# Attention and FP4 feed-forward on eight cores: another order for packing, norm, loads and maxima in the projections, and for units and low parts in attention

## The chip, the cores and the metric

One Trainium2 chip, all 8 cores. Each core computes one half (512 rows) of one of four batch elements, and no core waits for another. The metric is the device time in microseconds (us) of the slowest core. Engines: PE is TensorE (PEld its weight loads), DVE VectorE, ACT ScalarE, POOL GpSimd, SP SyncE, which here only issues DMAs.

## The reference

Per batch element, with x of 1024 x 512 and a context of 1601 x 512, all float32:

```
x = x + attention(layernorm(x), ctx)    # 16 heads of 64; q, k, v with biases; softmax over 1601 keys; output product Wo, bo
x = x + ffn(layernorm(x))               # gate, up: 1408 x 512; down: 512 x 1408; silu(gate) * up
```

In the feed-forward part both the weights and the activations of every product are quantised to FP4 and back: blocks of 16 along the last dimension, scale = max|block| / 6, values rounded to the grid 0, 0.5, 1, 1.5, 2, 3, 4, 6. The kernel keeps float32 accuracy by splitting each operand into a high part (the type that PE multiplies) and a low part (the rest): hi x hi + hi x lo + lo x hi, three products of PE for one.

## The kernel before, in words

Four blocks follow one another, with a barrier of all engines after each: `project` (k, v, q, and beside them the packing of the FP4 weights), `attend`, `project_out`, `ffn`. The change touches `Front`, `project` and `attend`.

**Project.** A list `outs` (L253 to L259) gives the outputs in the order in which every engine serves them. Outputs 0 to 31 are k (two halves of 512 features, four column stretches of the context, four blocks of 128 features), 32 to 57 are v (two halves, 13 tiles of keys), from 58 on q (eight blocks, the fourth to eighth of them with the maxima of head 0 between). One output of v or q is 12 products of 128x512. PE writes it to one of six banks (`made`), ACT copies the high part out of the bank, with the bias, into one of four stages (L568, L570; `o_hi`), DVE the low part (L670, L672; `o_lo`, which frees the bank), SP stores the stage to DRAM (L386), and the stage is free when the store has landed (`stored`). All that else has to be done hangs on outputs: `beside[o]` lists splits of the next weights ("w", ACT L544 and DVE L587) and context stretches ("ctx", L549 and L593), the layernorm of x ("norm", at output 48: DVE L600 to L611 with one square root on ACT), and its four transposed tiles ("turn", at outputs 51 to 54: PE L516 to one bank, ACT L581, DVE L683; a turn waits for the low part of the one before). Each engine does what is listed for an output right after its own work for that output.

**Packing.** 19 pieces of the feed-forward weights (11 of 128x1024 of gate and up, 8 of 128x704 of down) are loaded by POOL's queue (L434) to a ring of three. DVE prepares each in seven steps (L624 to L639), which `steps_at[o]` spreads evenly over outputs 4 to 59; POOL then adds and subtracts a rounding constant (L451, L453) and issues the load of three pieces later. The ring of `magic` has two slots.

**First maxima.** Softmax needs for each query the maximum of its scores. It is found ahead: 13 units for each head (L224), 12 of 128x512 and one of four 66-column tails, each into a bank that DVE reduces (L234, L236). The results are joined (L239), transposed on PE ("turn_max"), split in two rows (L662, L664; in attention L1012, L1014) and placed by two small DMAs in rows 96 and 97 of `query_b` (`place_max`, L218), which the scores then subtract. Head 0's units run in `project`. They wait for `key_b` and `query_c` of head 0 and for `clear` (L182 to L198): POOL's constants, the mask row (L195) among them. `clear(0)` stands in POOL's queue ahead of the last piece, 18, and also waits until the last v output is made, because it writes over the context; `clear(1)` comes after all pieces.

**Attend.** 16 heads of 13 tiles, 208 slots. A slot e is: the first item of `beside[e]`, the scores of tile e + 2 (two products, L884 and L885, to a ring of three banks), the weighed values of tile e with the high part (L895), the other items, the product with the low part of an earlier tile (L905). ACT takes the exponential twice (L967 to p_hi, L969 back to the bank), DVE the low part (L1000; it frees the bank). The sum over keys of the high parts is POOL's: one addition for each tile but the first (L821, L825) up to tile `pooled(h)` - 1 = 11; tile 12's sum is an extra product on PE (L904). The items, all using two banks in turn, are the 13 units of the head after next (at most one in a slot, from slot 5 of a head to slot 4 of the next), "turn_max" in slot 6 and "out" in slot 5: 12 small products that bring the finished head into rows (L929 to L932); DVE divides (L1018, L1020) and POOL adds the bias bv (L810). In slot 5 "out", in slot 6 "turn_max" is the first item, and the unit comes behind. Head 1's 13 units all run in slots 0 to 4. SP first loads `key_a` and `val` of head 1, waits for the stores, loads bv, and then for each head in turn the tiles of the head after (L201 `key_b`, L837 `query_c`, L207 `key_a`, ...) and its maxima.

## Time and profile before

| | us |
|---|---|
| median of 3 runs (700.59, 701.05, 757.24) | 701.05 |
| the profiled execution's own time | 697.65 |
| its span, slowest core (core 5 of 8; 686.0 to 695.9) | 695.9 |
| busy in the span: PE / DVE / POOL / ACT | 631.5 / 549.6 / 446.2 / 348.8 |
| project ends, first product of attention | 212.6 |

The span runs from the first to the last instruction of a core; 1.75 us of the execution's time lie around it. Busy times count no issues, waits or branches. In a timeline a line is: start, duration, engine, line of the kernel, operation, output<-inputs, shape, number of instructions, and in brackets how long the engine idled before it and what ended that. A matmul's duration includes the time in which the next is already under way.

### The profile page before, as it was taken

To read this page: it belongs to the slowest core of one execution; us is meant where nothing else is said; L and a number is where in the kernel's file an instruction comes from. 1 tells how busy PE (TensorE), PEld (TensorE's weight loads), DVE (VectorE), ACT (ScalarE), POOL (GpSimd) and SP (SyncE) were. 2 spreads that over 40 slices of the span, in tenths; PEclk is the share of its full clock that TensorE was granted. 3 is DMA by queue.
4 is the path that set the end of the run, shared out by engine and by line. 5 is a ranking of instruction groups with operands and counts; after the bars stand their busy time and mean duration, and the time that the engine had idled before them with its cause. 6 is when DMAs were issued, how large, how long until landed. Compare 5 with 4: busy or idle time off the path is not lost. (4 is left out here: it accounts for less than half of the span.)

```text
span 695.9 us, 9737 instructions; the slowest of 8 cores (686.0 to 695.9 us)
## 1 busy us (share of the span) xinstructions
PE 631.5 (91%) x3151; PEld 520.4 (75%) x3151; DVE 549.6 (79%) x1007; ACT 348.8 (50%) x636; POOL 446.2 (64%) x392
## 2 busy tenths in 40 slices
PE   4899799988697799999999999999998974799997
PEld 4789688867584577777777777777767874799996
DVE  2399899996667788888888998888756989867675
ACT  3443123331215577777777877777874242222221
POOL 2038677734647578877778777777865554865752
...
GB/s 234 226 245 224 338 249 274 331 247 206 220 244 213 177 135 126 141 151 151 150 152 143 128 129 133 130 135 111 69 54 76 1 0 1 0 1 1 2 1 61
DMA packets 63413, 97.62 MB, mean 140 GB/s; under 512 B 6017, under 2 KB 43010, under 8 KB 63362
## 3 DMA queue, kind: packets, MB, share of 16 engines
...
## 5 line engine op out<-in xcount | busy, mean ns | idle before, releaser
L825 POOL TENSOR_TENSOR att_acc<-att_acc,att_p_hi 128x512 f32<-128x512 f32 x157 | 202.0, 1287 | 42.7 <-ACT att_p_hi L967 24.5
L967 ACT ACTIVATE att_p_hi<-att_s_bank 128x512 fp32r<-128x512 f32 x208 | 125.0, 601 | 70.8 <-PE att_s_bank L885 65.6
L1000 DVE TENSOR_TENSOR att_p_lo<-att_s_bank,att_p_hi 128x512 fp32r<-128x512 f32 x208 | 140.1, 674 | 9.7 <-ACT att_s_bank L969 8.8
L234 DVE TENSOR_REDUCE front_pmax<-att_c_bank 128x1 f32<-128x512 f32 x180 | 120.6, 672 | 9.6 <-PE att_c_bank L224 9.6
L969 ACT ACTIVATE att_s_bank<-att_s_bank 128x512 f32<-128x512 f32 x208 | 124.9, 600 | 0.0
L451 POOL TENSOR_TENSOR proj_a<-proj_a,proj_magic 128x1024 f32<-128x1024 f32 (+1 forms) x19 | 39.9, 2101 | 84.3 <-DVE proj_magic L639 84.2
L507 PE MATMUL proj_obank<-front_arena,proj_w_hi 128*128 128x384 f32 (+2 forms) x224 | 60.1, 350 | 9.1 <-DVE front_stage L672 7.7
L507 PE MATMUL proj_obank<-proj_w_hi,front_arena 128*128 128x512 f32 x208 | 68.2, 406 | 0.0
L884 PE MATMUL att_s_bank<-front_arena 128*128 128x512 f32 x143 | 60.6, 424 | 2.7 <-DMA front_arena<-front_nmax_rows 2.5
L885 PE MATMUL att_s_bank<-front_arena 128*128 128x512 f32 x143 | 57.3, 400 | 0.0
L895 PE MATMUL att_o_bank<-att_p_hi,front_arena 128*128 128x512 f32 x143 | 56.8, 397 | 0.0
L905 PE MATMUL att_l_bank<-att_p_lo,front_arena 128*66 128x512 f32 x143 | 55.0, 396 | 0.0
L224 PE MATMUL att_c_bank<-front_arena 128*128 128x512 f32 x120 | 49.3, 411 | 4.8 <-DVE front_nmax_rows L1014 3.3
L507 PEld LDWEIGHTS proj_obank<-front_arena,proj_w_hi 128*128 128x128 f32 x224 | 41.3, 193 | 11.7 <-DVE front_stage L672 5.9
L507 PEld LDWEIGHTS proj_obank<-proj_w_hi,front_arena 128*128 128x128 f32 x208 | 40.1, 193 | 9.6
L507 PE MATMUL proj_obank<-proj_w_lo,front_arena 128*128 128x512 f32 x104 | 42.0, 404 | 0.0
L570 ACT ACTIVATE front_stage<-proj_obank,proj_bk 128x384 fp32r<-128x384 f32 (+2 forms) x32 | 18.7, 593 | 45.5 <-DMA dram_k_parts<-front_stage 45.3
L507 PE MATMUL proj_obank<-front_arena,proj_w_lo 128*128 128x384 f32 (+2 forms) x112 | 38.9, 347 | 0.0
L224 PEld LDWEIGHTS att_c_bank<-front_arena 128*128 128x128 f32 x120 | 22.7, 190 | 21.4 <-DVE front_nmax_rows L1014 7.6
L568 ACT ACTIVATE front_stage<-proj_obank 128x512 fp32r<-128x512 f32 x26 | 15.4, 598 | 45.4 <-PE proj_obank L507 19.1
L884 PEld LDWEIGHTS att_s_bank<-front_arena 128*128 128x128 f32 x143 | 27.6, 193 | 13.0 <-issue 4.5
L1450 POOL TENSOR_TENSOR kept_hidden<-kept_hidden,ffn_magic 128x384 f32<-128x384 f32 (+1 forms) x16 | 15.1, 941 | 34.6 <-DVE ffn_magic L1582 34.6
...
## 6 DMA issues: line engine op xcount, KB each, us to landing
dram_v_parts<-front_stage SPq DMA_DIRECT2D x26, 512.0 KB, 5.2
...
proj_a<-in_w_gate_up POOLq DMA_DIRECT2D x11, 512.0 KB, 7.1
...
dram_q_parts<-front_stage SPq DMA_DIRECT2D x8, 512.0 KB, 3.5
```

Source lines behind the costliest of these rows:

```text
L224: return nc.tensor.matmul(bank[:], tiles.query_c[:, qt * P:(qt + 1) * P], tiles.key_b[:, c * self.WIDE:(c + 1) * self.WIDE], start=True, s ...
L234: return self.nc.vector.tensor_reduce(self.pmax[h % 2][:, qt, c:c + 1], bank[:], AX.X, ALU.max)
L451: nc.gpsimd.tensor_tensor(slot, slot, mag, ALU.add).then_inc(snapped, 1)
L507: last = nc.tensor.matmul(bank[:, 0:n], lhs, rhs, start=(k == 0 and s == v == 0), stop=(k == DK - 1 and s == 1))
L825: nc.gpsimd.tensor_tensor(acc[h % 2][:], acc[h % 2][:], p_hi[e % HI_RING][:].bitcast(F32), ALU.add).then_inc(summed, 1)
L884: nc.tensor.matmul(bank[:], tiles.key_a[:, keys], tiles.query_a[:], start=True, stop=False)
L885: nc.tensor.matmul(bank[:], tiles.key_b[:, keys], tiles.query_b[:], start=False, stop=True).then_inc(scored, 1)
L895: nc.tensor.matmul(o_bank[h % O_RING][:], heads[h % HEAD_RING].val[:, t, 0:2 * DH], p_hi[e % HI_RING][:], start=(t == 0), stop=(t == KT - ...
L905: nc.tensor.matmul(l_bank[0:ROW, :], heads[h % HEAD_RING].val[:, t, DH:DH + ROW], p_lo[e % LO_RING][:], start=(t == 0), stop=(t == KT - 1) ...
L967: nc.scalar.activation(p_hi[e % HI_RING][:], s_bank[e % S_RING][:], ACT.Exp, scale=DH ** -0.5).then_inc(hi_made, 1)
L969: nc.scalar.activation(s_bank[e % S_RING][:], s_bank[e % S_RING][:], ACT.Exp, scale=DH ** -0.5).then_inc(exped, 1)
L1000: nc.vector.tensor_tensor(p_lo[e % LO_RING][:], s_bank[e % S_RING][:], p_hi[e % HI_RING][:].bitcast(F32), ALU.subtract).then_inc(lo_made, 1)
```

## The change

In `project`: packing steps run from output 6 (in effect 8) to 60 instead of 4 to 59, and are shared out by what is left of each output's time after DVE's other work (`DVE_WORK`), none beside weight splits; the norm moves from output 48 to 36, the turns from 51, 52, 53, 54 to 49, 51, 53, 55; POOL's first loads wait for the first low part of the context; SP issues context stretch 2 ahead of wk's second half; `clear(0)` moves ahead of piece 17; five units of head 1 are added after "turn_max", ahead of the last q output; head 0's maxima are placed by POOL's queue; `key_a` and `val` of head 1 are loaded in `project`. In `attend`: `pooled(h)` is 13 instead of 12 for all heads but the last; the unit of slot 6 moves to slot 5; units come first in a slot, "out" and "turn_max" after the scores and the weighed values; in slot 5 DVE does both units and the low parts of three tiles (5, 6, 7) ahead of the division; bv is loaded after head 2's tiles. The feed-forward blocks don't change.

```diff
--- before.py
+++ after.py
@@ -143,7 +143,7 @@
 
 
 
-    RING, STAGES, CLEARS = 3, 4, 10
+    RING, STAGES, CLEARS, EARLY_UNITS = 3, 4, 10, 5
     BLOCKS = 2 * 4 * (FEATS // 2 // P) + 2 * KT + FEATS // P
     CUT, WIDE = 3, BANK
     TAIL = KCOLS - CUT * WIDE
@@ -163,8 +163,8 @@
         self.v_loaded = [m.sem(f"v_loaded{i}") for i in range(self.RING)]
         self.max_placed = [m.sem(f"max_placed{i}") for i in range(self.RING)]
         self.stored = [m.sem(f"stored{i}") for i in range(self.STAGES)]
-        self.first_query, self.queried, self.cleared, self.mask_loaded = (
-            m.sem(n) for n in ("first_query", "queried", "cleared", "mask_loaded"))
+        self.first_query, self.queried, self.cleared, self.mask_loaded, self.first_placed = (
+            m.sem(n) for n in ("first_query", "queried", "cleared", "mask_loaded", "first_placed"))
 
     def context(self, part):
         return self.arena[:, part, :].rearrange("p (k n) -> p k n", k=DK)
@@ -212,10 +212,16 @@
         src = v_parts[half, :, :, at * 2 * DH:(at + 1) * 2 * DH].rearrange("t p d -> p t d")
         sp.dma_start(tiles.val[:, :, 0:2 * DH].bitcast(F32), src).then_inc(self.v_loaded[par], 16)
 
-    def place_max(self, sp, par, tiles, rows):
+    def placed(self, h):
+
+        if h == 0:
+            return self.first_placed, 32
+        return self.max_placed[h % self.RING], 32 * (h // self.RING + (h % self.RING > 0))
+
+    def place_max(self, sp, par, tiles, rows, done):
         for r in range(2):
             row = tiles.query_b[self.MAX_ROW + r:self.MAX_ROW + r + 1, :].bitcast(F32)
-            sp.dma_start(row.rearrange("r (t q) -> r t q", t=XT), rows[:, r, :]).then_inc(self.max_placed[par], 16)
+            sp.dma_start(row.rearrange("r (t q) -> r t q", t=XT), rows[:, r, :]).then_inc(done, 16)
 
     def unit_product(self, bank, tiles, unit):
         qt, c = unit
@@ -252,10 +258,10 @@
 
     outs = [(j, mb, c) for j in (0, 1) for c in range(len(KC)) for mb in range(MB)]
     outs += [(j, t, 0) for j in (2, 3) for t in range(KT)]
-    units = [("max", u, 0) for u in Front.UNITS]
+    units = [("max", u, h) for h, n in ((0, len(Front.UNITS)), (1, Front.EARLY_UNITS)) for u in Front.UNITS[:n]]
     queries = [(j, mb, 0) for j in (4, 5) for mb in range(MB)]
     outs += queries[0:3] + units[0:4] + queries[3:4] + units[4:8] + queries[4:5] + units[8:11] + queries[5:6]
-    outs += units[11:] + queries[6:7] + [("turn_max", 0, 0)] + queries[7:8]
+    outs += units[11:13] + queries[6:7] + [("turn_max", 0, 0)] + units[13:] + queries[7:8]
     NO = len(outs)
     blocks = [o for o in range(NO) if outs[o][0] in range(len(HALVES))]
     first_out = [min(o for o in blocks if outs[o][0] == j) for j in range(len(HALVES))] + [NO]
@@ -268,9 +274,9 @@
     beside[6].append(("w", 1))
     for j in range(2, len(HALVES)):
         beside[first_out[j - 1] + 1].append(("w", j))
-    beside[first_out[3] + 3].append(("norm", 0))
+    beside[first_out[2] + 4].append(("norm", 0))
     for t in range(XT):
-        beside[first_out[3] + 6 + t].append(("turn", t))
+        beside[first_out[3] + 4 + 2 * t].append(("turn", t))
 
 
     PIECES = [("gu", i) for i in range(GU_TILES // 2)] + [("d", i) for i in range(2 * RT)]
@@ -290,9 +296,15 @@
                 packed.d_scale[:, t, half * cols // GROUP:(half + 1) * cols // GROUP])
 
     steps = [(i, k) for i in range(len(PIECES)) for k in range(STEPS)]
-    LEAD, END = 4, first_out[4] + 2
-    steps_at = [steps[len(steps) * (o - LEAD) // (END - LEAD):len(steps) * (o + 1 - LEAD) // (END - LEAD)]
-                if LEAD <= o < END else [] for o in range(NO)]
+    LEAD, END = 6, first_out[4] + 3
+    DVE_WORK = {"ctx": 6, "w": 8, "norm": 18, "turn": 2}
+    share, debt = [0], 0
+    for o in range(NO):
+        spare = (7 if outs[o][0] in (0, 1) else 9) - 2 - sum(DVE_WORK[what] for what, _ in beside[o]) - debt
+        inside = LEAD <= o < END
+        debt = max(0, -spare) if inside else 0
+        share.append(share[-1] + (max(spare, 0) if inside else 0))
+    steps_at = [steps[len(steps) * share[o] // share[-1]:len(steps) * share[o + 1] // share[-1]] for o in range(NO)]
 
     with ExitStack() as ctx:
         m = Memory(nc, ctx, "proj")
@@ -394,16 +406,13 @@
             for n, src in (("k", bk), ("q", bq)):
                 sp.dma_start(bias[n][:], src.rearrange("(m p) -> p m", p=P), allow_slow_non_contiguous=True
                              ).then_inc(b_loaded, 16)
+            load_ctx(2)
             load_w(1)
             sp.dma_start(front.mask_raw[Front.MASK_ROW:Front.MASK_ROW + 1, :], mask).then_inc(front.mask_loaded, 16)
-            load_ctx(2)
             load_ctx(3)
             for o in range(NO):
                 if o in number:
                     store(o)
-                elif outs[o][0] == "turn_max":
-                    sp.wait_ge(o_lo, o + 1)
-                    front.place_max(sp, 0, first, front.nmax_rows[0])
                 if o == first_out[4] - 1:
 
                     sp.wait_ge(made, first_out[4])
@@ -413,6 +422,10 @@
                     front.load_key_a(sp, 0, first, k_parts, 0)
                     front.load_val(sp, 0, first, v_parts, 0)
                     front.load_key_b(sp, 1, front.head(1), k_parts, 1)
+                if outs[o] == queries[4]:
+                    front.load_key_a(sp, 1, front.head(1), k_parts, 1)
+                if outs[o] == queries[6]:
+                    front.load_val(sp, 1, front.head(1), v_parts, 1)
                 if o == first_out[1]:
 
                     sp.wait_ge(ctx_lo, DK * len(KC))
@@ -436,10 +449,11 @@
             for part in range(2):
                 nc.gpsimd.memset(key[part][:, :, KEYS:].bitcast(F32), 0.0).then_inc(padded, 1)
             make_identity(nc, pool, ident, consts)
+            pool.wait_ge(ctx_lo, DK)
             for i in range(A_RING):
                 load(i)
             for i in range(len(PIECES)):
-                if i == len(PIECES) - 1:
+                if i == len(PIECES) - 2:
                     pool.wait_ge(packed_done, i)
                     pool.wait_ge(made, first_out[4])
                     front.clear(pool, 0, first)
@@ -456,6 +470,8 @@
                     load(i + A_RING)
             pool.wait_ge(packed_done, len(PIECES))
             front.clear(pool, 1, front.head(1))
+            pool.wait_ge(o_lo, outs.index(("turn_max", 0, 0)) + 1)
+            front.place_max(pool, 0, first, front.nmax_rows[0], front.first_placed)
 
         @block.tensor
         def _(pe):
@@ -478,10 +494,12 @@
                     pe.wait_ge(o_lo, o - OB + 1)
                     if j == "max":
                         if i == Front.UNITS[0]:
-                            pe.wait_ge(front.kc_loaded[0], 16)
+                            pe.wait_ge(front.kc_loaded[c], 16)
                             pe.wait_ge(front.first_query, 16)
-                            pe.wait_ge(front.cleared, Front.CLEARS)
-                        front.unit_product(obank[o % OB], first, i).then_inc(made, 1)
+                            pe.wait_ge(front.cleared, Front.CLEARS * (c + 1))
+                            if c == 1:
+                                pe.wait_ge(front.queried, 7 * 16)
+                        front.unit_product(obank[o % OB], front.head(c), i).then_inc(made, 1)
                     else:
                         pe.wait_ge(max_joined, 1)
                         nc.tensor.transpose(obank[o % OB][0:XT, 0:P], front.nmax[:], ident[:]).then_inc(made, 1)
@@ -651,7 +669,7 @@
             for o in range(NO):
                 if outs[o][0] == "max":
                     dve.wait_ge(made, o + 1)
-                    front.unit_max(obank[o % OB], 0, outs[o][1]).then_inc(o_lo, 1)
+                    front.unit_max(obank[o % OB], outs[o][2], outs[o][1]).then_inc(o_lo, 1)
                     if outs[o][1] == Front.UNITS[-1]:
                         dve.wait_ge(o_lo, o + 1)
                         front.join_max(0).then_inc(max_joined, 1)
@@ -717,7 +735,7 @@
     ROW = DH + 2
 
     def pooled(h):
-        return KT - 1 if h < HEADS - 1 else KT - 4
+        return KT if h < HEADS - 1 else KT - 4
 
     def summed_by(h, t):
 
@@ -727,9 +745,16 @@
     for h in range(1, HEADS):
         end = (h - 1) * KT + UNITS_END
         for n, u in enumerate(UNITS):
-            plan[end - len(UNITS) + n if h > 1 else n * end // len(UNITS)].append(("max", h, u))
+            if h > 1:
+                at = end - len(UNITS) + n
+                plan[at - 1 if at % KT == TURN_AT else at].append(("max", h, u))
+            elif n >= Front.EARLY_UNITS:
+                plan[(n - Front.EARLY_UNITS) * end // (len(UNITS) - Front.EARLY_UNITS)].append(("max", h, u))
         plan[(h - 1) * KT + TURN_AT].append(("turn_max", h, None))
         plan[h * KT + OUT_AT].append(("out", h - 1, None))
+
+    for items in plan:
+        items.sort(key=lambda item: item[0] != "max")
 
     last_work = [("out", HEADS - 1, None)]
     beside, use = {}, 0
@@ -847,13 +872,10 @@
             def place_max(h):
 
                 sp.wait_ge(c_freed, use_of("turn_max", h) + 1)
-                front.place_max(sp, h % HEAD_RING, heads[h % HEAD_RING], nmax_rows[h % 2])
-
-            front.load_key_a(sp, 1, heads[1], k_parts, 1)
-            load_val(1)
+                front.place_max(sp, h % HEAD_RING, heads[h % HEAD_RING], nmax_rows[h % 2], max_placed[h % HEAD_RING])
+
             for i in range(Front.STAGES):
                 sp.wait_ge(front.stored[i], 16 * len(range(i, Front.BLOCKS, Front.STAGES)))
-            sp.dma_start(bv_all, bv.rearrange("(o n) -> o n", o=1).to_broadcast([P, FEATS])).then_inc(bv_loaded, 16)
             for h in range(1, HEADS):
                 ahead = h + HEAD_RING - 2
                 if ahead < HEADS:
@@ -864,6 +886,9 @@
                     if ahead >= HEAD_RING:
                         sp.wait_ge(lo_weighed, (ahead - HEAD_RING + 1) * KT)
                     load_val(ahead)
+                if h == 1:
+                    sp.dma_start(bv_all, bv.rearrange("(o n) -> o n", o=1).to_broadcast([P, FEATS])
+                                 ).then_inc(bv_loaded, 16)
                 place_max(h)
 
             sp.dma_start(wo_raw[:], wo.rearrange("(k p) n -> p k n", p=P)).then_inc(wo_loaded, 16)
@@ -877,7 +902,7 @@
                 tiles = heads[par]
                 if t == 0:
                     pe.wait_ge(kq_loaded[par], key_a_queries(h))
-                    pe.wait_ge(max_placed[par], 32 * (h // HEAD_RING + 1))
+                    pe.wait_ge(*front.placed(h))
                 if e >= S_RING:
                     pe.wait_ge(lo_made, e - S_RING + 1)
                 bank = s_bank[e % S_RING]
@@ -940,7 +965,7 @@
                 if e == 1:
                     pe.wait_ge(consts, 5)
                 todo = list(beside[e])
-                if todo:
+                if todo and todo[0][1] == "max":
                     shared(*todo.pop(0))
                 if e + AHEAD < TILES:
                     scores(e + AHEAD)
@@ -1007,7 +1032,7 @@
                     front.unit_max(bank, h, what).then_inc(c_freed, 1)
                 elif kind == "turn_max":
                     if h >= 2:
-                        dve.wait_ge(max_placed[(h - 2) % HEAD_RING], 32 * ((h - 2) // HEAD_RING + 1))
+                        dve.wait_ge(*front.placed(h - 2))
                     rows = nmax_rows[h % 2]
                     nc.vector.tensor_copy(rows[:, 0, :].bitcast(F32R), bank[0:XT, 0:P]).then_inc(row_split, 1)
                     dve.wait_ge(row_split, h)
@@ -1030,8 +1055,15 @@
 
             for e in range(TILES):
                 h, t = divmod(e, KT)
-                low(e)
-                for item in beside[e]:
+                if t not in (OUT_AT + 1, OUT_AT + 2):
+                    low(e)
+                todo = list(beside[e])
+                if t == OUT_AT:
+                    for after in (e + 1, e + 2):
+                        if todo and todo[0][1] == "max":
+                            shared(*todo.pop(0))
+                        low(after)
+                for item in todo:
                     shared(*item)
                 if t == UNITS_END - 1 and h + 1 < HEADS:
                     join_max(h + 1)
```

## Rows read from the trace of the kernel before

**Rows 1.** All cores: span and granted clock, the slowest core of eight
```profile
core 5: 695.9 us, clock 0.966
```

**Rows 2.** Windows of core 5: busy time of each engine in chosen stretches
```profile
core 5: us, PE busy (x) PEld busy (x) DVE busy (x) ACT busy (x) POOL busy (x), PEclk, DMA share, GB/s
35.05:161.92 126.87, 116.07 (x548) 101.19 (x547) 118.97 (x191) 38.31 (x57) 79.33 (x47) 0.97 0.83 272
100.00:150.00 50.00, 50.00 (x216) 40.16 (x215) 47.45 (x81) 16.01 (x24) 31.76 (x21) 1.00 0.89 298
161.92:170.43 8.51, 8.51 (x37) 6.73 (x37) 4.33 (x8) 2.18 (x4) 1.07 (x2) 0.84 0.49 182
182.25:190.42 8.17, 2.87 (x13) 2.03 (x11) 6.10 (x6) 3.18 (x3) 7.77 (x10) 0.88 0.93 222
193.95:199.65 5.70, 5.70 (x23) 4.54 (x23) 2.21 (x4) 0.69 (x1) 5.37 (x10) 0.88 1.11 249
...
212.40:225.70 13.30, 11.59 (x38) 7.39 (x38) 10.54 (x18) 8.55 (x15) 12.16 (x20) 0.87 1.00 230
404.27:423.18 18.91, 18.55 (x94) 14.35 (x95) 16.62 (x32) 14.73 (x29) 14.81 (x13) 1.00 0.62 139
```

**Rows 3.** Timeline of PE, key projections: first, worst and last of six stalls
```profile
19.86 0.64 PE L470 MATMUL proj_obank<-front_arena,proj_w_hi 128*128 128x448 f32 x2 [0.92 <-DVE front_arena L647]
...
74.53 0.62 PE L507 MATMUL proj_obank<-front_arena,proj_w_hi 128*128 128x384 f32 x2 [3.77 <-DVE front_stage L672]
...
85.83 0.63 PE L507 MATMUL proj_obank<-front_arena,proj_w_hi 128*128 128x386 f32 x2 [1.12 <-DVE front_stage L672]
```

**Rows 4.** Timeline of PE, from the turns of x to attention's first product
```profile
158.62 1.09 PE L516 MATMUL proj_tbank<-kept_ident,proj_raw 128*128 128x128 f32 x4 [4.00 <-DVE proj_xt_lo L683]
...
190.52 2.05 PE L224 MATMUL proj_obank<-front_arena 128*128 128x512 f32 x4 [5.40 <-POOL front_arena L198]
192.36 0.63 PE L507 MATMUL proj_obank<-proj_xt_hi,proj_w_hi 128*128 128x512 f32 x1
...
196.52 1.10 PE L224 MATMUL proj_obank<-front_arena 128*128 128x512 f32 x4
...
212.61 0.76 PE L884 MATMUL att_s_bank<-front_arena 128*128 128x512 f32 x1 [2.47 <-DMA front_arena<-front_nmax_rows]
```

**Rows 5.** Timeline of PE, attention: head 2's first unit, one steady period
```profile
229.65 0.80 PE L224 MATMUL att_c_bank<-att_key_b,att_query_c 128*128 128x512 f32 x1 [3.97 <-DMA att_query_c<-dram_q_parts]
...
403.52 0.40 PE L905 MATMUL att_l_bank<-att_p_lo,front_arena 128*66 128x512 f32 x1
404.27 0.50 PE L224 MATMUL att_c_bank<-att_key_b,att_query_c 128*128 128x512 f32 x1 [0.36 <-DVE front_nmax_rows L1014]
...
423.18 0.50 PE L224 MATMUL att_c_bank<-front_arena 128*128 128x512 f32 x1 [0.36 <-DVE front_nmax_rows L1014]
```

**Rows 6.** Timeline of DVE, the packing: a slow weight split, piece 17 prepared
```profile
67.96 3.93 DVE L587 TENSOR_TENSOR proj_w_lo<-proj_wraw,proj_w_hi 128x2048 fp32r<-128x2048 f32 x1 [0.63 <-ACT proj_w_hi L544]
...
178.13 0.52 DVE L639 TENSOR_SCALAR proj_magic<-proj_magic 128x704 f32<-128x704 f32 x1
```

**Rows 7.** Timeline of POOL: its first pass over piece 17 of the packing
```profile
178.73 1.71 POOL L451 TENSOR_TENSOR proj_a<-proj_a,proj_magic 128x704 f32<-128x704 f32 x1 [4.72 <-DVE proj_magic L639]
```

**Rows 8.** Timeline of SP's queue: head 0's maxima placed, head 2's query_c loaded
```profile
209.30 1.34 SPq L218 DMA_DIRECT2D front_arena<-front_nmax_rows  x2
...
216.88 2.35 SPq L837 DMA_DIRECT2D att_query_c<-dram_q_parts  x1
```

**Rows 9.** Lines L195 (mask row) and L434 (POOL's loads): duration ns min/median/max
```profile
L195 POOL TENSOR_SCALAR front_arena<-front_mask_raw x2: 1528/2350/3171, 185.5 to 197.1; 1x1601 fp32r<-1x1601 uint8 x2
...
L434 POOL DMA_DIRECT2D proj_a<-in_w_gate_up x11: 722/722/906, 2.2 to 103.2; - x11
```

**Rows 10.** POOL's groups by form, whole kernel: its sums of the weights
```profile
L825 POOL TENSOR_TENSOR att_acc<-att_acc,att_p_hi 128x512 f32<-128x512 f32 x157 | 202.0, 1287 | 42.7 <-ACT att_p_hi L967 24.5
```

**Rows 11.** DMA issues of the page: packing loads, KB each, median us to landing
```profile
proj_a<-in_w_gate_up POOLq DMA_DIRECT2D x11, 512.0 KB, 7.1
```

## The prediction

> **What bounds the kernel now.** The spans come first: the eight cores agree, the slowest stands at 695.9 us [rows 1], and its rows carry the argument. Then the windows: TensorE (PE) is busy in all of 100 to 150 us, 216 products, so one starts every 0.23 us, and for 18.55 of 18.91 us of a steady head [rows 2]. It bounds these stretches, and a gain there is work or idle time taken off PE. Between them PE stalls, and its timeline says for whom: six stalls in the key projections, 9.9 us (0.92, 1.31, 1.23, 1.59, 3.77, 1.12; first, worst and last are shown) [rows 3]; 4.00 us at the turns of x; 5.40 us before the first maxima, for POOL's clearing; 2.47 us before attention [rows 4]; 3.97 us for head 2's query_c; and a hiccup in every head [rows 5]. Third, behind the projection stalls stands VectorE (DVE): busy 118.97 of the 126.87 us from 35.05 to 161.92, a queue served in order, where the packing sits between the low parts that free PE's banks.
>
> **The first maxima: a chain over three engines.** They need clear(0), which now waits for piece 17. DVE prepared that by 178.65 [rows 6], POOL went over it (two passes of 1.71, to 182.25) [rows 7] and cleared in 8.17 us, to 190.42 [rows 2]; PE's 5.40 us ended at 190.52. After the change clear(0) waits for piece 16 alone. When is that done? At 161.92 DVE had reached step 3 of piece 16 at output 52; the new plan has its end at output 55. Three low parts, two turns, three steps are left: 4.33 us busy in 161.92 to 170.43 [rows 2] plus one low part (0.68), 5.0. Served without idling this ends at 166.9. It ends earlier by what the start saves, estimated at 1.5 (0 to 2.7), and by DVE idle time that goes, 1 of 7.9 (0 to 4.7): 164.4. POOL adds 3.5, clear(0) 8.2: the maxima start near 176.1 instead of 190.5, **14.4 us earlier**. Bounds: nothing saved and 2 us of lateness from a transfer, 10; everything saved and clear(0) as short as clear(1), 5.7 us [rows 2], 21.
>
> The edits work together here, and I price them as one chain. Loads: POOL's three 512 KB loads wait for the first context product, and context 2 goes ahead of wk's second half; this can remove 0.92 and 1.31 and shorten 1.23 [rows 3]. Packing by room: no steps beside a weight split. The worst stall, 3.77, ended behind a split of 3.93 us [rows 6] and 2.0 us of packing ahead of the low part; those 2.0 go, the part that comes from the stores stays, since ScalarE there waits for stores. Norm at output 36: its 6 us of DVE lie two outputs after a split, but six PE banks of 2.8 us cover up to 14 us of lateness; turns two outputs apart leave 5.6 us for t_lo instead of 2.8, so of 4.00 us I keep 0 to 3. PE would then finish v near 164.5 (176.7 less most of 16.7 us of stalls and half clock), reach the maxima 8.3 us later, 172.8, and still stall some 3.3 us: **PE stops being the bound there, the DVE-POOL chain is late next**, and a PE gain beyond it buys nothing. So I don't add those stalls to the 14.4.
>
> **The clock.** After 5.40 us of idleness PE runs at 1.2 GHz: four units take 2.05 us instead of 1.10, and seven products 0.43 us apart instead of 0.23 [rows 4]: 2.4 us. With a stall of about 3.3 us this may or may not come back: half, **1.2**, between 0 and 2.4.
>
> **Five units of head 1 ahead of the last query output.** They add 5 x 0.23 = **1.2 us** of PE, cost. Their five reductions (0.60 each) lie on DVE beside that output's 2.8 us; at worst 0.6 more. place_max moves to POOL's queue, behind clear(1), whose end near 188 (176.1 and two pieces of 3.5 and 5.7) is ahead of the maxima's turn near 192. Two issues on SP took 1.34 us [rows 8]; POOL's loads take 0.72 to 0.91 each [rows 9], so 1.8 at most, and 4 us of PE work now lie between turn and last output. I take 0; without cover 2.
>
> POOL's clear shows the other engine's hand: one mask row takes 1.53 or 3.17 us [rows 9], the long one while DVE splits and packs. The Trainium skill (SBUF — State Buffer, "SBUF: two separate sides") says that a DVE two-port operation locks GpSimd out of the shared port, and that a DMA issued from GpSimd then waits for its descriptors, 620 ns becoming 3100. The spread of the mask row agrees; the loads' maximum of 0.91 us does not show the factor. By the rule two blocked issues would take 6.2 us and attention would start about 3 us later, 670 in all; by the rows, 667. During place_max DVE reads PSUM, which is my reason for the rows.
>
> **Head 0.** From 212.61 to 229.65 are 17.0 us [rows 4, 5]: 13.1 of five slots, in which 18 DVE instructions (10.54 of 13.30 us) pace [rows 2], then 3.97 waiting for query_c. Five reductions fewer: **3.0** (PE's 29 products, 6.7 us, fit below; between 1 and 3). query_c was issued at 216.88 [rows 8], behind key_a and val of head 1 and the bias, 2.1 MB at 230 GB/s [rows 2]; they are issued under the query outputs or after it now. It should land near 6 us after the barrier, head 2's first unit comes at 10: the **4.0** go (2 to 4), and the half clock after it, seven products by 0.2, **1.5** (0 to 1.5). Sum 8.5. What is late next is POOL, which starts summing 6 us after the barrier; out(0) may wait 0 to 2, I take 0.
>
> **Steady heads.** Two things leave PE. pooled(h) = KT removes one product (L904) in 15 heads: 15 x 0.23 = **3.5**. The hiccup: between the starts at 403.52 and 404.27 [rows 5] lie 0.75 us instead of 0.23, and the first product after it needs 0.1 more: 0.62, since the unit waits for turn_max's bank. The trace has 13 such stalls, of which two are shown [rows 5]. With the maxima two slots early, turn_max behind the scores and no unit in its slot, DVE has 1.2 us for its 0.6: 13 x 0.62 = **8.1**. Does a wait replace it? out now needs the bank of a unit of its own slot. Slot 5 would start 13.03 us after slot 7 of the head before; DVE, continuous at 0.60 an instruction, frees that unit at 14.1, PE gets there at 14.2. So 0, at most 0.45 x 14 = 6 lost. The low parts of two more tiles under the 2.6 us of out keep DVE, which waited 1.8 there, from falling behind. POOL gains a sum: 12 sums at 1.39 (1.29 [rows 10] and 0.10 between), 0.05 for the first, and a bias of 0.7 make 17.4 us against a period of 18.91 - 0.23 - 0.62 = 18.06. It fits by 0.6; were it short, this gain would stop.
>
> **Sum.** 14.4 + 1.2 - 1.2 + 8.5 + 3.5 + 8.1 = 34.5 us. The profiled execution took 697.65 for a span of 695.9, so 663 by itself; it lies 3.4 below the median of the three timed runs, 701.05, and 2.9 below the fastest of them, 700.59. The saving is taken off the median: 666.6, **667 us**. The feed-forward part is untouched.
>
> **Rivals.**
> A. POOL becomes the bound of attention: for, 17.4 of 18.06 us and a late start; against, its sums keep 1.29 us beside a busy DVE. At 1.5 us a sum the period stays 18.9: 11.6 given back, 678.
> B. The projections give it back: saturated stores hold ScalarE, packing lags, clear(0) comes 3 to 5 us earlier only, and half clock stays: 677 to 680. For: DMA shares of 0.83 to 0.89 over the projections [rows 2], stores over 7 us late around the worst stall. Against: the end of that chain is counted work.
> A and B together: 690.
> C. Slower: the packing loads. One slot of the ring of three costs DVE 6 us, POOL 4.8 + 0.3, issue 0.7 [rows 9], landing 7.1 [rows 11], 18.9 for three pieces, 6.3 each, just DVE's own pitch. Each us more of landing adds 0.33 us to each of 16 pieces, 5.3, and DVE, in order, passes it on to PE. The first loads are now late, two head-1 loads join the queue: at 6.5 us more (13.6) the gain is gone, at 9.5 the kernel stands at 717. Against: total bytes are equal, and DVE shows no wait for these loads now.
>
> **Numbers.** Forecast 0.72, A 0.09, B 0.10, both 0.06, C 0.03. A measurement of this kernel tells about 2%, 14 us, from no change: faster (below 687) 0.91, same 0.06, slower 0.03. The likeliest case spans 657 (10 more from the projections) to 676; the range reaches A and B: 657 to 682.
>
> **What would show it.** Right: units start near 176 with a PE stall of 2 to 5 us that ends on POOL; no 4 us stall at query_c; periods of 18.1 us without L904; DVE's wait at L1018 shrunk. Wrong: periods of 18.9 with ScalarE waiting on POOL (A); store waits and units after 183 (B); DVE waiting for proj_a's loads (C).

## The result and the profile after the change

The changed kernel takes 703.54 us (median of 14 runs, 699.9 to 741.25) where the kernel before takes 700.01 (14 runs): ratio 1.0045, interval 1.0028 to 1.0063. By the 2% that a measurement tells apart, that is no change; the forecast was 667, its range 657 to 682. The profiled execution took 702.19 us, the span of its slowest core, core 1, is 700.4 us. In some executions of every kernel the cores of one die, or of both, were granted a lower clock and ran longer: medians include these, ratios leave them out, four experiments on one chip have no ratio because of them, and in the profiled executions that lower clock comes only behind the stages read below.

Three marks on TensorE's timeline, read on each of the eight cores and averaged, say where time went: the first product of the maxima, attention's first score, and the first transpose of the out-projection (the end of attention). A stage is the time between two of them.

| kernel, us | first maxima product at | from there to the first score | attention | its end at |
|---|---|---|---|---|
| before | 186.7 | 21.7 | 314.7 | 523.1 |
| forecast, laid onto these | 172.3 | 21.7 | 294.6 | 488.6 |
| changed | 182.7 | 30.4 | 314.5 | 527.6 |

Attention was to lose 20.1 us (8.5 + 3.5 + 8.1) and lost 0.2. The maxima were to start 14.4 us earlier and start 4.0 earlier, and the stretch behind them, taken as unchanged, grew by 8.7.

**Attention.** Windows of the changed kernel, core 1 (busy time with count of each engine, granted clock, DMA share, GB/s):

```profile
core 1: us, PE busy (x) PEld busy (x) DVE busy (x) ACT busy (x) POOL busy (x), PEclk, DMA share, GB/s
...
245.00:500.00 255.00, 249.70 (x1188) 196.24 (x1187) 216.67 (x397) 188.60 (x360) 207.49 (x168) 0.93 0.56 124
...
400.00:420.00 20.00, 19.57 (x100) 15.39 (x98) 18.02 (x36) 16.00 (x32) 17.22 (x15) 1.00 0.66 144
420.00:430.00 10.00, 9.56 (x42) 7.80 (x41) 5.67 (x12) 3.39 (x8) 6.57 (x6) 0.66 0.32 77
```

The same window of the kernel before, core 1:

```profile
245.00:500.00 255.00, 250.25 (x1275) 194.09 (x1275) 221.70 (x416) 197.94 (x378) 199.44 (x163) 1.00 0.58 129
```

TensorE is just as busy as before, 249.70 against 250.25 of 255 us, and gets 1188 products done where it got 1275: its granted clock is 0.93 (0.95 on the seven others) where it was 1.00. The timeline of TensorE in the changed kernel, core 1, shows both losses; first the start of the final products of several heads, then one such place in full:

```profile
242.91 0.41 PE L954 MATMUL att_c_bank<-att_halves,att_o_raw 128*128 128x66 f32 x2 [0.45 <-DVE front_pmax L240]
263.17 0.41 PE L954 MATMUL att_c_bank<-att_halves,att_o_raw 128*128 128x66 f32 x2 [0.43 <-DVE front_pmax L240]
...
402.00 0.41 PE L954 MATMUL att_c_bank<-att_halves,att_o_raw 128*128 128x66 f32 x2 [0.43 <-DVE front_pmax L240]
...
419.85 0.39 PE L230 MATMUL att_c_bank<-front_arena 128*128 128x512 f32 x1
420.68 0.41 PE L954 MATMUL att_c_bank<-att_halves,att_o_raw 128*128 128x66 f32 x2 [0.44 <-DVE front_pmax L240]
...
422.48 0.33 PE L957 MATMUL att_c_bank<-att_ones,att_acc 128*128 128x2 f32 x2
422.68 0.62 PE L954 MATMUL att_c_bank<-att_halves,att_o_raw 128*128 128x66 f32 x2
423.10 0.64 PE L955 MATMUL att_c_bank<-kept_ident,att_o_low 66*128 66x66 f32 x2
...
428.86 0.63 PE L909 MATMUL att_s_bank<-front_arena 128*128 128x512 f32 x1
429.29 0.53 PE L910 MATMUL att_s_bank<-front_arena 128*128 128x512 f32 x1
429.65 0.40 PE L920 MATMUL att_o_bank<-att_p_hi,front_arena 128*128 128x512 f32 x1
...
442.52 0.41 PE L954 MATMUL att_c_bank<-att_halves,att_o_raw 128*128 128x66 f32 x2 [0.44 <-DVE front_pmax L240]
```

Ahead of the final products of heads 0 to 12 TensorE stands 0.43 to 0.48 us for VectorE's reduction of the unit in the same slot (L240): the bank that the final products take was that unit's. Then come twelve narrow products (66 or 2 columns wide, where most have 512), and within them, at 422.68, the pitch goes from 0.23 to 0.43 us, that is from 2.4 to 1.2 GHz, until 429.29. The period from 402.00 to 420.68 is 18.68 us, a clean one; from 242.91 to 263.17 it is 20.26, from 420.68 to 442.52 21.84. On this core 4 of 12 whole periods are clean, 7 are 20.3 long and one 21.8, so half clock costs 7 x 1.6 + 3.2 = 14.4 us there. On all eight cores 56 of 96 periods are long; before, none was, and the period was 18.91 on core 5 [rows 2] and 18.95 in the mean.

**Projections.** TensorE's stalls of over 0.6 us on core 1 of the changed kernel, from the key projections to attention's first score (against [rows 3, 4]):

```profile
36.95 0.90 PE L525 MATMUL proj_obank<-front_arena,proj_w_hi 128*128 128x384 f32 x2 [3.27 <-DVE front_stage L690]
81.64 1.01 PE L525 MATMUL proj_obank<-front_arena,proj_w_hi 128*128 128x386 f32 x2 [3.78 <-DVE front_stage L690]
124.88 0.50 PE L525 MATMUL proj_obank<-proj_w_hi,front_arena 128*128 128x512 f32 x1 [2.28 <-DVE front_stage L688]
156.14 0.76 PE L534 MATMUL proj_tbank<-kept_ident,proj_raw 128*128 128x128 f32 x4 [3.84 <-DVE proj_xt_lo L701]
190.18 1.99 PE L230 MATMUL proj_obank<-front_arena 128*128 128x512 f32 x3 [2.02 <-DVE front_pmax L240]
204.78 0.27 PE L505 MATMUL proj_obank<-kept_ident,front_nmax 128*4 128x128 f32 x1 [1.91 <-DVE front_nmax L245]
213.97 0.77 PE L909 MATMUL att_s_bank<-front_arena 128*128 128x512 f32 x1 [4.82 <-PEq L309]
```

The first four add up to 13.2 us; on core 5 before, the six of the key projections and the one at the turns were 9.9 + 4.0 = 13.9. In the mean of the eight cores such stalls are 12.9 us, and 12.1 before. Fewer, longer, one of them new (124.88, behind the normalisation), and no less in sum. The 5.40 us for GpSimd's clearing are gone: the first maxima product, at 184.06, waits for nothing, as GpSimd was done at 183.0. Behind it are three waits that were shorter or absent.

### The profile page after: what moved, and what is told of

Read it like the earlier page. It is cut to its first block and busy times, and to the rows that moved or that the text cites. A ratio compares the mean times of both kernels' runs of the same rounds, so it can differ in the third digit from the quotient of the medians.

```text
span 700.4 us, 9738 instructions; the slowest of 8 cores (693.6 to 700.4 us)
## 1 busy us (share of the span) xinstructions
PE 637.8 (91%) x3136; PEld 529.9 (76%) x3136; DVE 553.6 (79%) x1007; ACT 347.4 (50%) x636; POOL 470.2 (67%) x409
## 5 line engine op out<-in xcount | busy, mean ns | idle before, releaser
L850 POOL TENSOR_TENSOR att_acc<-att_acc,att_p_hi 128x512 f32<-128x512 f32 x172 | 221.3, 1286 | 49.2 <-ACT att_p_hi L992 28.6
L1025 DVE TENSOR_TENSOR att_p_lo<-att_s_bank,att_p_hi 128x512 fp32r<-128x512 f32 x208 | 141.6, 681 | 16.2 <-ACT att_s_bank L994 15.9
L240 DVE TENSOR_REDUCE front_pmax<-att_c_bank 128x1 f32<-128x512 f32 x175 | 118.7, 679 | 5.9 <-PE att_c_bank L230 5.7
L909 PE MATMUL att_s_bank<-front_arena 128*128 128x512 f32 x143 | 61.4, 430 | 5.9 <-PEq L309 4.8
L930 PE MATMUL att_l_bank<-att_p_lo,front_arena 128*66 128x512 f32 x143 | 59.7, 429 | 0.0
L910 PE MATMUL att_s_bank<-front_arena 128*128 128x512 f32 x143 | 59.5, 416 | 0.0
L920 PE MATMUL att_o_bank<-att_p_hi,front_arena 128*128 128x512 f32 x143 | 58.9, 412 | 0.0
L230 PE MATMUL att_c_bank<-front_arena 128*128 128x512 f32 x115 | 47.5, 415 | 0.7 <-DVE front_pmax L240 0.7
L588 ACT ACTIVATE front_stage<-proj_obank,proj_bk 128x384 fp32r<-128x384 f32 (+2 forms) x32 | 18.8, 596 | 47.1 <-DMA dram_k_parts<-front_stage 43.8
L909 PEld LDWEIGHTS att_s_bank<-front_arena 128*128 128x128 f32 x143 | 29.2, 204 | 14.6 <-issue 6.4
L920 PEld LDWEIGHTS att_o_bank<-att_p_hi,front_arena 128*128 128x128 f32 x143 | 28.6, 200 | 7.3 <-ACT att_p_hi L992 0.3
```

Of the source, the lines that this page charges most:

```text
L230: return nc.tensor.matmul(bank[:], tiles.query_c[:, qt * P:(qt + 1) * P], tiles.key_b[:, c * self.WIDE:(c + 1) * self.WIDE], start=True, s ...
L240: return self.nc.vector.tensor_reduce(self.pmax[h % 2][:, qt, c:c + 1], bank[:], AX.X, ALU.max)
L850: nc.gpsimd.tensor_tensor(acc[h % 2][:], acc[h % 2][:], p_hi[e % HI_RING][:].bitcast(F32), ALU.add).then_inc(summed, 1)
L909: nc.tensor.matmul(bank[:], tiles.key_a[:, keys], tiles.query_a[:], start=True, stop=False)
L910: nc.tensor.matmul(bank[:], tiles.key_b[:, keys], tiles.query_b[:], start=False, stop=True).then_inc(scored, 1)
L920: nc.tensor.matmul(o_bank[h % O_RING][:], heads[h % HEAD_RING].val[:, t, 0:2 * DH], p_hi[e % HI_RING][:], start=(t == 0), stop=(t == KT - ...
```

## The experiments

With each result stand the kernel's four stage numbers, in the order of the table above. Four chips were used: one for the experiments a to d, one for e to h, one for i to l, one for m and n. Kernels with equal projections differ in their first maxima product by up to 3 us between executions (179.6 to 182.7), but hardly in the stretch behind it (30.2 to 30.8 us in five of them), so stages and not ends are compared.

### Attention's slots

**a_slots_back**

```diff
-                if todo and todo[0][1] == "max":
+                if todo:
                     shared(*todo.pop(0))
...
-        items.sort(key=lambda item: item[0] != "max")
...
-                plan[at - 1 if at % KT == TURN_AT else at].append(("max", h, u))
+                plan[end - len(UNITS) + n].append(("max", h, u))
...
-                if t not in (OUT_AT + 1, OUT_AT + 2):
-                    low(e)
+                low(e)
```

> The changed kernel with the order inside attention's slots 5 and 6 as in the kernel before (final products and turn first in their slots, units behind them, VectorE's low parts in plain order); the pooled thirteenth tile, the five early units, the loads and the whole of the projections stay as changed. Theory A (the new order costs: VectorE's unit reduction now frees the bank of the final products late, TensorE stands 0.45 us ahead of them, and its clock falls to half in or behind the twelve narrow products): the granted clock in attention is 1.00 again on all cores, 1260 or more products between 245 and 500 us where the changed kernel has 1188 to 1227, a slot period of 18.7 us, and the whole takes about 691 us. Theory B (the clock falls for another reason, as the missing product at slot 12 or the early units): the clock stays at 0.93 to 0.95 there and the time at 702 to 705 us.

688.39 us, ratio 0.9871 (0.9829 to 0.9913). Stages 180.6, 30.2, 303.3, 514.1. Windows, core 1:

```profile
245.00:500.00 255.00, 250.38 (x1267) 191.51 (x1266) 221.12 (x411) 202.53 (x386) 220.15 (x179) 1.00 0.58 132
```

TensorE's timeline, core 1, the first final products of two heads:

```profile
406.13 0.33 PE L950 MATMUL att_c_bank<-att_halves,att_o_raw 128*128 128x66 f32 x2
...
424.92 0.33 PE L950 MATMUL att_c_bank<-att_halves,att_o_raw 128*128 128x66 f32 x2
```

Clock 1.00 on all eight cores, periods of 18.8 us with no stand ahead of the final products, and 11.2 us less attention than in the changed kernel. Theory A holds: the new slot order is the loss.

**c_unit_first**

```diff
+                todo = list(beside[e])
+                if t == OUT_AT and todo and todo[0][1] == "max":
+                    shared(*todo.pop(0))
                 if t not in (OUT_AT + 1, OUT_AT + 2):
                     low(e)
-                todo = list(beside[e])
```

(the slot's second unit stays between the low parts of the next two tiles)

> The changed kernel with one order on VectorE turned at slot 5: the reduction of the slot's first unit, whose bank the final products wait for, comes ahead of the slot's low part and no longer behind it. TensorE's order is untouched. Theory A (the 0.45 us stand ahead of the narrow products brings the clock down): the stand goes, the clock in attention is 1.00 or close, and with 15 x 0.45 us less and the half-speed stretches gone the time is 686 to 692 us. Theory B (the narrow stretch alone, now between units, brings the clock down): the stand goes, 15 x 0.45 = 7 us less at most, the clock stays at 0.93 to 0.95, 696 to 699 us. Theory C (the low part that is now late is a new wait for the scores): 702 us or more.

683.81 us, ratio 0.9796 (0.9741 to 0.985). Stages 179.6, 30.5, 297.7, 507.8. Windows, then TensorE's timeline, core 1:

```profile
245.00:500.00 255.00, 253.77 (x1293) 199.69 (x1292) 227.22 (x415) 206.99 (x397) 222.95 (x181) 1.00 0.58 132
```

```profile
400.27 0.39 PE L230 MATMUL att_c_bank<-front_arena 128*128 128x512 f32 x1
400.61 0.41 PE L954 MATMUL att_c_bank<-att_halves,att_o_raw 128*128 128x66 f32 x2
...
418.79 0.41 PE L954 MATMUL att_c_bank<-att_halves,att_o_raw 128*128 128x66 f32 x2
```

The same twelve narrow products at the same place, without the stand ahead of them: clock 0.99 to 1.00, TensorE busy 253.8 of 255 us, and a period of 18.18 us, where the prediction had 18.06. Theory A again, by one reduction moved ahead of one subtraction, and the time is 2 us under its range. Attention is 16.8 us shorter than in the changed kernel. The stand costs 0.50 us (18.68 less 18.18) in each of 13 heads, 6.5 us, so the half clock cost the other 10 in the mean. It has not gone altogether: 10 of 96 periods still have 1.6 us of it.

**d_spread**

```diff
+                spread = e % KT == OUT_AT + 1 and e >= KT
+                if spread:
+                    shared(*held, qts=[1])
                 weigh_high(e)
+                if spread:
+                    shared(*held, qts=[2])
...
+                    shared(*held, qts=[3])
```

(the first three narrow products stay in slot 5)

> The changed kernel with the twelve narrow products of each head's end in four groups of three, the first at the end of slot 5 and the others between the wide products of slot 6, in place of one stretch of 2.7 us. The work is the same. Theory A (the clock falls because of the narrow stretch with the stand ahead of it): clock 1.00 in attention and 688 to 694 us, though the stand of 0.45 us may stay. Theory B (the clock falls by the stand of TensorE alone, wherever narrow products are): 0.93 to 0.95 and 702 to 706 us.

702.38 us, ratio 1.0074 (1.0044 to 1.0103). Stages 181.4, 30.6, 314.0, 526.0. Windows, then TensorE's timeline, core 1:

```profile
245.00:500.00 255.00, 241.83 (x1222) 190.60 (x1222) 218.30 (x405) 191.17 (x365) 213.00 (x172) 0.99 0.57 124
```

```profile
418.59 0.41 PE L954 MATMUL att_c_bank<-att_halves,att_o_raw 128*128 128x66 f32 x2 [0.46 <-DVE front_pmax L240]
```

On the clock theory A holds: the stand of 0.46 us stays, more idle time comes (242 us busy), and the clock is 0.97 to 0.99, with 15 of 96 periods long by half clock. On the time it fails: the bank is held for longer and the next unit waits 0.60 us in 13 heads (core 1) until VectorE's division has freed it, which takes back what the clock gives. So neither the narrow stretch alone (c_unit_first) nor the stand with only three narrow products behind it (d_spread) brings the clock down to 0.93 to 0.95; the stand right ahead of all twelve (the changed kernel) does.

**b_pooled**

```diff
-        return KT - 1 if h < HEADS - 1 else KT - 4
+        return KT if h < HEADS - 1 else KT - 4
```

> The kernel before with one edit: the thirteenth tile of heads 0 to 14 goes into GpSimd's sum, so TensorE's separate product of the sums goes. Theory A (TensorE sets attention's time and GpSimd has room): 15 x 0.23 = 3.5 us less, 696 to 697 us, clock 1.00 in attention. Theory B (GpSimd's chain becomes the bound at the head change): a wait of the final products on GpSimd appears, 0 to 0.5 us a head, and the time stays at 700 to 708 us. Theory C (that product is what kept the clock up): granted clock below 1.00 in attention and 705 us or more.

695.36 us, ratio 0.9983 (0.9955 to 1.0011). Stages 186.2, 21.9, 312.0, 520.1. Attention is 2.7 us shorter, the clock 1.00, no wait for GpSimd. Theory A by the profile, with 2.7 of its 3.5 us; the time alone can't tell it from nothing. In the periods the gain is 0.14 us and not 0.23 (18.95 to 18.81), 1.8 us in 13 of them; the rest comes before the first final products, where the cores of one execution differ by 5 us or more, and is not shown to be this edit's. Compared with this kernel, a_slots_back has everything else of the change in attention's head 0, the same period of 18.81, and 8.7 us less (303.3 against 312.0).

### The start of attention

**e_loads_late**

```diff
-                if outs[o] == queries[4]:
-                    front.load_key_a(sp, 1, front.head(1), k_parts, 1)
-                if outs[o] == queries[6]:
-                    front.load_val(sp, 1, front.head(1), v_parts, 1)
...
+            front.load_key_a(sp, 1, heads[1], k_parts, 1)
+            load_val(1)
             for i in range(Front.STAGES):
```

> c_unit_first with the loads of head 1's key_a and values where they were before: ahead of attention's loop on SP, no longer between the last stores of the queries. Theory A (the 0.8 MB and 0.8 MB between those stores make their landing 9.6 us in place of 3.5, ScalarE waits 5.3 us for a stage and the turn of the maxima comes late): from the first product of maxima to attention's first score 26 to 28 us in place of 30.4, and 2 to 4 us less than c_unit_first, 680 to 682 us. Theory B (those us are the five early groups' and the stage wait only hides behind them): 30 us as before, time unchanged within 1 us, or 1 to 2 us more where head 1's loads come late at the first head change.

686.72 us, ratio 0.9846 (0.9822 to 0.987). Stages 180.6, 27.6, 303.0, 511.2. TensorE's timeline, core 1:

```profile
209.65 0.47 PE L907 MATMUL att_s_bank<-front_arena 128*128 128x512 f32 x1 [2.46 <-PEq L309]
...
225.77 0.79 PE L230 MATMUL att_c_bank<-att_key_b,att_query_c 128*128 128x512 f32 x1 [5.72 <-DMA att_query_c<-dram_q_parts]
```

Theory A on the stretch: 2.9 us less, and 2.46 us ahead of the first score. But attention is 5.3 us longer: the wait for head 2's query_c, which the prediction took off [rows 5], is back. The early loads cost about 3 and bring about 5, and the time misses the 680 to 682 of theory A.

**f_late_and_place**

```diff
+                elif outs[o][0] == "turn_max":
+                    sp.wait_ge(o_lo, o + 1)
+                    front.place_max(sp, 0, first, front.nmax_rows[0], front.first_placed)
...
-            front.place_max(pool, 0, first, front.nmax_rows[0], front.first_placed)
```

> e_loads_late and with it head 0's maxima rows placed by SP at their turn, as in the kernel before, no longer by GpSimd at its program's end. Theory A (the two DMAs of GpSimd's queue hold its barrier until they have landed and the queue is drained): TensorE's idle ahead of attention's first score falls from 4.7 to 6.2 us to about 2.5 us, as before, and the time is 2 us under e_loads_late. Theory B (the barrier waits for SP's own last loads or for ScalarE and VectorE): idle and time as in e_loads_late.

689.32 us, ratio 0.9875 (0.9845 to 0.9905). Stages 181.1, 27.3, 302.7, 511.2; the idle ahead of the first score is 2.45 to 2.54 us in both. Theory B: with the loads late, it does not matter which queue places the rows.

**m_values_last**

```diff
-                if outs[o] == queries[6]:
+                if outs[o] == queries[7]:
                     front.load_val(sp, 1, front.head(1), v_parts, 1)
```

> c_unit_first with the load of head 1's values moved by one query block, behind the last store of the projections; key_a of head 1 stays where it is. Theory A (the maxima rows' transfers, in flight with 0.8 MB of values, hold GpSimd ahead of the barrier): they land in 2 to 4 us in place of 5.5 to 7.7, the idle ahead of attention's first score is 2.5 us on most cores, first product of maxima to first score 28 to 29 us in place of 30.5, attention 298 to 299 us: 1 to 2 us less than c_unit_first. Theory B (the queries' stores are late behind key_a and set the end): idle and 30.5 us as they were, time the same.

686.12 us, ratio 0.9802 (0.9777 to 0.9827). Stages 182.4, 30.1, 298.1, 510.6; idle ahead of the first score 2.98 to 4.71 us (3.13 to 6.59 in n_unit_first_again, on the same chip). DMA issues of core 1, 183 to 212 us (KB, median us to landing), then the timelines of GpSimd and of SP's queue:

```profile
dram_q_parts<-front_stage SPq DMA_DIRECT2D x8, 512.0 KB, 7.5
front_arena<-front_nmax_rows POOLq DMA_DIRECT2D x2, 2.0 KB, 5.2
```

```profile
206.10 1.07 POOL L224 DMA_DIRECT2D front_arena<-front_nmax_rows  x2 [6.89 <-DVE front_nmax_rows L682]
```

```profile
210.97 0.47 SPq L213 DMA_DIRECT2D front_arena<-dram_v_parts  x1
```

Between the theories: against n_unit_first_again the landing shrinks by 1.6 us and the idle by 1.2 in the mean of the cores, the stretch by 0.7. The values are issued 4.9 us behind the rows, yet the rows take 5.2 us to land: the values are not what holds them. What is left of the early loads is key_a between the stores, so it is enough for most of the loss; how that splits between late stores and late rows stays open.

**j_order**: e_loads_late, with head 2's key_b and query_c ahead of head 1's key_a and values on SP

```diff
+            front.load_key_b(sp, 2, third, k_parts, 2)
...
                 sp.dma_start(tiles.query_c[0:DH, :].bitcast(F32), q_parts[0, feats, :]).then_inc(kc_loaded[par], 16)
+                if h == 2:
+                    front.load_key_a(sp, 1, heads[1], k_parts, 1)
+                    load_val(1)
```

> e_loads_late with the loads of attention's start in another order on SP: head 2's key_b and query_c first, then head 1's key_a and values, then the rest of head 2. Theory A (the early loads helped only because head 2's key_b and query_c then stood behind 1.6 MB less; e_loads_late's TensorE waits 3.2 to 5.7 us for query_c of head 2): that wait goes, first score at 208 as in e_loads_late and attention 298 us long as in c_unit_first, so 2 to 3 us less than c_unit_first: 681 to 682 us. Theory B (head 1's key_a or values are then what is late at the first head change): a wait of 2 to 6 us for key_a or val shows and the time is 683 to 687 us.

690.74 us, no ratio. Stages 181.4, 27.4, 307.0, 515.8. TensorE's timeline, core 1:

```profile
236.92 0.77 PE L910 MATMUL att_s_bank<-front_arena 128*128 128x512 f32 x1 [6.69 <-issue]
```

Theory B, and dearer than it said: query_c is in time, and head 1's first scores wait 6.7 us here, 10.8 on core 3, for key_a or the maxima rows, which SP issues behind all of head 2's loads. With both loads behind the last store of the projections, either order leaves one of them late.

### The projections

**i_clear_only**

```diff
-                if i == len(PIECES) - 1:
+                if i == len(PIECES) - 2:
```

> The kernel before with one edit: GpSimd clears head 0's tiles ahead of the piece before the last, no longer ahead of the last. Theory A (that alone is the gain of the projections: the first product of maxima stood 5.40 us for GpSimd's clearing): the stand goes, the first product comes at 181 in place of 186.5 us, and the time falls by 3 to 5 us, to 692 to 694 us where before is 697. Theory B (VectorE's late packing takes its place for the second group of units, as in the changed kernel where TensorE stands 2.0 us there and then runs at half clock): first product at 181, first score only 1 to 3 us earlier, 695 to 698 us.

Runs of 704.24 to 710.33 us, no ratio, so no verdict on the time. Stages 179.7, 26.5, 314.1, 520.3. TensorE's timeline, core 1:

```profile
73.61 1.01 PE L507 MATMUL proj_obank<-front_arena,proj_w_hi 128*128 128x384 f32 x2 [3.79 <-DVE front_stage L672]
...
155.81 0.63 PE L516 MATMUL proj_tbank<-kept_ident,proj_raw 128*128 128x128 f32 x4 [3.39 <-DVE proj_xt_lo L683]
185.88 2.29 PE L224 MATMUL proj_obank<-front_arena 128*128 128x512 f32 x4 [2.64 <-DVE front_stage L672]
```

One line brings the first maxima product 7.0 us forward, and the stretch behind it is 4.8 longer: TensorE stands 2.64 us there, behind VectorE, still packing beside the query outputs, and runs at half clock after it. Theory B, 2.2 us left.

**h_plan_back**: c_unit_first with the packing's even plan, the normalisation and the turns as before

```diff
-    LEAD, END = 6, first_out[4] + 3
+    LEAD, END = 4, first_out[4] + 2
...
-    beside[first_out[2] + 4].append(("norm", 0))
+    beside[first_out[3] + 3].append(("norm", 0))
```

> c_unit_first with the packing's plan and the places of the normalisation and the turns of x as in the kernel before (evenly from output 4 to the first query block's second; norm three outputs into the last value block, turns from the sixth); the clearing ahead of the last piece but one, the loads and the early groups stay. Theory A (packing by VectorE's room is what takes TensorE's stands of the projections away and brings the first group of maxima from 186.3 to 181.1 us): first group at 185 to 187 us and 4 to 6 us more in all, 688 to 690 us. Theory B (GpSimd's clearing ahead of the piece before the last did it, and the plan only moved the stands): first group at 180 to 182 us, time within 1.5 us of c_unit_first.

Runs of 686.29 to 741.29 us, ratio 0.9896 (0.965 to 1.0141), too wide for the time. Stages 180.6, 33.2, 298.4, 512.2. Theory B on the first product: the new plan brings it no further forward than the old one does with the clearing moved. Behind it the plan is worth some 2.7 us (33.2 against 30.5 in c_unit_first, on another chip).

**k_order_end**: j_order with `LEAD, END = 6, first_out[4]`

> j_order with the packing's last step planned for the last value block, three outputs earlier. Theory A (VectorE's packing steps in the first query outputs are what TensorE's 2.0 us stand at the second group of units waits for): that stand goes and with it the half clock behind it, 2 to 3.5 us less than j_order. Theory B (the steps only move ahead, where VectorE is busy 38 of 40 us, and TensorE stands there instead): the stand goes, the first product of maxima comes 2 us later, no gain over j_order.

694.74 to 706.3 us, no ratio. Stages 183.4, 30.3, 306.8, 520.4: the stand at the second group is gone, the first product 2.0 us later, and a stand of 5.1 us comes behind the normalisation and one of 5.5 at the turn of the maxima (core 1). Theory B, and worse. In each of the four places tried for the packing and its clearing (before, changed, i_clear_only, this one) TensorE waits for VectorE somewhere.

**g_no_early** and **l_order_no_early**: c_unit_first and j_order with `EARLY_UNITS = 0`

> c_unit_first with none of head 1's groups of maxima in the projections: all 13 stand in head 0's slots, as in the kernel before. The loads stay ahead. Theory A (the prediction's: five groups cost their 1.2 us of TensorE in either place): first score 1.2 us earlier, time unchanged within 1 us. Theory B (in the projections they cost VectorE's and the bank ring's time, 5 x 0.6 to 1 us, while head 0 has room for them beside its wait on GpSimd's clearing and its start): first unit to first score 26 to 27 us in place of 30.4 and 2 to 4 us less in all. Theory C (head 0 has no room, what stood before the change): first score earlier and the time 1 to 3 us more.

Runs of 686.23 to 697.87 us, ratio 0.9887 (0.9673 to 1.0102). Stages 180.8, 30.4, 299.9, 511.2. No theory on the stretch: it is as long, the time only moved into the idle ahead of the first score (3.8 to 8.3 us), and attention is 2.2 longer than in c_unit_first.

> j_order with none of head 1's five early groups in the projections. Now the wait at the end of the projections, which hid the answer in g_no_early, is the short one. Theory A (the prediction's 1.2 us of TensorE): first score 1.2 us earlier than in j_order and attention 1.2 us longer. Theory B (VectorE and the bank ring make them dearer beside the last query blocks): first score 2 to 4 us earlier, attention 1.2 to 2.2 us longer, 1 to 2 us less in all.

689.41 us, no ratio. Stages 180.4, 25.5, 302.4, 508.2. With the short wait at the end, five groups fewer shorten the stretch by 1.9 us: between theory A's 1.2 and B's 2 to 4. Attention can't be compared, as its waits for loads differ.

**n_unit_first_again**: c_unit_first on another chip

> c_unit_first once more, for its time on this chip beside m_values_last. If its gain is the kernel's and not the chip's: ratio to the kernel before 0.975 to 0.985, clock in attention 0.99 to 1.00, first product to first score 30.5 us and attention 297 to 299 us. If it was the chip's: a ratio of 0.99 or more.

685.52 us, ratio 0.9785 (0.9752 to 0.9819), stages 181.9, 30.8, 296.5, 509.2. The gain is the kernel's: c_unit_first beats the kernel before by about 2% on two chips. By the end of attention only l_order_no_early comes as early (508.2 against 507.8 and 509.2), on a chip of its own.

## Why the prediction was wrong, by its steps

**Steady heads: "So 0, at most 0.45 x 14 = 6 lost".** This step failed, and with it the largest part. The place was named and bounded well (at most 6 us; measured 0.50 a period, 6.5 in 13 heads), but the value taken was the lower end, on a race in which VectorE was to free the bank at 14.1 us and TensorE to arrive at 14.2. Such a margin is no cover. VectorE has the low part of tile 5 ahead of the reduction in its queue; with the two exchanged (c_unit_first) the wait is gone. What had no term at all is that this idle moment stands right ahead of the narrow products and takes the clock with it: another 10 us in the mean of the cores. Without the wait the hiccup's 0.62 us a head come out, 18.79 less 18.18 = 0.61 between a_slots_back and c_unit_first. The stage shows less than 8.1: attention is only 5.6 us shorter there (303.3 against 297.7; 296.5 in n_unit_first_again), since the first final products come 1.3 us later behind the first score and the half clock that is left takes 2.0 in the mean.

**Pooling the thirteenth tile, 3.5**: right in mechanism, too large in size: 2.7 measured, of which the periods show 1.8, as each falls by 0.14 us where the prediction took a whole product's 0.23. Rival A, GpSimd as the bound, did not come.

**Head 0, 8.5**: the gain was right, 8.7 between a_slots_back and b_pooled. But its price had no term: "they are issued under the query outputs" was counted as free. The queries' stores then land in 9.6 us (median, core 1), 6.6 before, and the stretch to the first score grows by about 3.

**The first maxima, 14.4.** The step that failed is "when is piece 16 done": the packing by room was to end at 164.4, its last pass on GpSimd at 167.9. On core 1 VectorE has it prepared at 172.9, GpSimd's second pass over it ends at 176.5 and the clearing at 183.0. VectorE's timeline (the low parts of outputs 52 and 55, and the last step of piece 16), then GpSimd's, changed kernel:

```profile
161.78 0.69 DVE L688 TENSOR_TENSOR front_stage<-proj_obank,front_stage 128x512 fp32r<-128x512 f32 x1
...
170.62 0.69 DVE L688 TENSOR_TENSOR front_stage<-proj_obank,front_stage 128x512 fp32r<-128x512 f32 x1 [0.36 <-ACT front_stage L586]
...
172.37 0.53 DVE L657 TENSOR_SCALAR proj_magic<-proj_magic 128x704 f32<-128x704 f32 x1
```

```profile
174.78 1.71 POOL L467 TENSOR_TENSOR kept_d_grid<-proj_a,proj_magic 128x704 bf16<-128x704 f32 x1
176.55 0.15 POOL L182 MEMSET front_arena<- 128x62 f32 x1
...
182.03 0.98 POOL L198 MEMSET front_arena<- 1x512 f32 x2
...
206.08 1.07 POOL L224 DMA_DIRECT2D front_arena<-front_nmax_rows  x2 [7.35 <-DVE front_nmax_rows L682]
213.78 0.10 POOL L820 MEMSET att_ones<- 128x2 f32 x1 [6.64 <-POOLq L309]
```

The end at output 55 was read rightly, the time was not: the three low parts up to it were added up as 5.0 us of VectorE's busy time, but each comes only when TensorE has made its output and ScalarE copied it, and from output 52's to 55's passed 8.8 us. The saving of TensorE's stalls that was to bring the outputs forward did not come: they moved with the packing instead of going. In the mean of the cores piece 16 is prepared 5.1 us later than before (171.7 against 166.6). i_clear_only and h_plan_back show that the clearing's place alone gives the gain: 7.0 us and 6.1, where the changed kernel's profile has 4.0 and other executions of its projections up to 7.1. TensorE itself was later still than the chain over GpSimd, 184.06 against 183.0, where the prediction had it 3.3 us ahead. The clearing ends 4.8 us earlier in the mean (181.8 against 186.5): rival B's "clear(0) comes 3 to 5 us earlier only" has the size, by another cause than its stores.

**place_max on GpSimd's queue, 0.** The two issues took 1.07 us, under the 1.8 that the prediction allowed. But the landing had no term: with the early loads the rows landed after 5.9 us, and the idle ahead of the first score is 5.2 us in the mean where it was 2.5 before; with the loads late it is 2.5 from either queue. The Trainium skill (SBUF — State Buffer, "SBUF: two separate sides") has DMAs of GpSimd's queue wait for their descriptors behind VectorE's two-port operations; VectorE was reading PSUM banks then, as the prediction said, and no run here tests the rule.

**Clock 1.2 and five units -1.2.** The units cost 1.9. The 1.2 for the clock did not come on core 1: behind the 2.02 us stand the granted clock was 0.72 in the mean of 190 to 196 us. And the sum had no term for work that the earlier first product merely brings ahead of VectorE's late packing: 4.8 us (i_clear_only). 4.8, 1.9 and 3, less 2.7 for the plan, make 7.0 of the 8.7 us by which that stretch grew. These differences come in part from different chips, and the remaining 1.7 us stay open.

Laid side by side: the projections were missed by 10.4 us at the first product and 8.7 behind it, attention by 19.9.
